# Half of the first head pairs of a decoder layer take another way into the score stacks

## What was changed

The first and second pair of the first batch stay with the selection matmuls. The third and fourth pair (odd slots of the stack tiles) go through memory: the odd partitions alone of the first key and query pieces are stored, and loaded back into the odd slots. Their norm rows are copied from `norm_pair` on chip by four small DMAs. The load of the second batch's rows is issued after the new stores. The odd slots are set to 1.0 at the start, and the memset of `k_stack` moves ahead of those of the placing tables. Twelve matmuls and four evictions go, and the order on TensorE, ScalarE and VectorE is closed up.

```diff
+            def odd_out(u):
+                cell = piece_dram[cell_of(0, u)].rearrange("a i p s -> p (a i) s")[1:P:2]
+                sp.wait_ge(piece1, u + 1)
+                sp.dma_start(cell[:, TOP_AT[u], :], piece[1:P:2, u, 0:1, :].bitcast(F32).to_broadcast([HALF, 2, S])).then_inc(piece_st[u], 16)
+                sp.wait_ge(rest_dve, u + 1)
+                sp.dma_start(cell[:, REST_AT[u], :], piece[1:P:2, u, 1:2, :].bitcast(F32)).then_inc(piece_st[u], 16)
+
+            def odd_load(u):
+                sp.wait_ge(ones_set, 4)
+                sp.wait_ge(piece_st[u], 32)
+                src = piece_dram[cell_of(0, u)].rearrange("a i (d z h) s -> z (a i d) h s", z=2, h=QUAD)
+                for z in range(2):
+                    sp.dma_start((k_stack, q_stack)[u][HALF * z:HALF * z + NORM, 1:QUAD:2, :].bitcast(F32), src[z][:, 1:QUAD:2, :]).then_inc(odd_ld, 16)
+
+            def odd_norms():
+                sp.wait_ge(ones_set, 4)
+                sp.wait_ge(norm_pair_set, 1)
+                for w, stack in enumerate((k_stack, q_stack)):
+                    for i in range(2):
+                        src, at = HALF * i + 32 * w, NORM + 2 * (1 - w) + i
+                        sp.dma_start(stack[at:at + HALF + 1:HALF, 1:QUAD:2, :].bitcast(F32),
+                                     norm_pair[src + 1:src + HC:2, :].bitcast(F32)).then_inc(odd_ld, 16)
+
+            odd_out(0)
+            odd_out(1)
             rows_in(1)
+            odd_norms()
+            odd_load(0)
+            odd_load(1)
             for u in range(2, 4):
                 top_out(0, u)
                 rest_out(0, u)
...
-                if first and p < HC // 2:
+                if first and p == 2:
+                    pe.wait_ge(odd_ld, 16 * 8)
+                if first and p < 2:
                     pe.wait_ge(placed_act, p + 1)
                     pe.wait_ge(placed_dve, p + 1)
...
             placed(1, 1)
             norms_first(1)
-            placed(2, 0)
             distances(0, 1, True)
-            placed(2, 1)
             x_transposed(1, 0, False)
-            placed(3, 0)
+            x_transposed(1, 1, False)
             distances(0, 2, True)
-            placed(3, 1)
-            x_transposed(1, 1, False)
             distances(0, 3, True)
...
             norm_1_first(1)
-            place(2)
-            exps(0, 1)
+            exps(0, 1, (0,))
             x_transposed(1, 0, True)
-            place(3)
-            exps(0, 2, (0,))
+            exps(0, 1, (1,))
             x_transposed(1, 1, True)
-            exps(0, 2, (1, 2))
+            exps(0, 1, (2,))
+            exps(0, 2)
...
             clamp(0, 0)
-            place(2)
+            x_split(1, 0, True)
             clamp(0, 1)
-            x_split(1, 0, True)
-            place(3)
             x_split(1, 1, True)
```

More of the change, by code:

```diff
@@ L179, in decoder_layer @@
         norm_first = sem("norm_first")
+        odd_ld = sem("odd_ld")
         norm1_first = sem("norm1_first")
@@ L322, in load @@
                 c = u // 2
-                if first and u == 2:
-                    sp.wait_ge(ones_set, 2)
                 if not first:
@@ L328, in load @@
                     sp.wait_ge(b_mm, H * (pb - 1) + HC * (c + 1))
-                sp.wait_ge(piece_st[u], 32 * (pb + c))
+                sp.wait_ge(piece_st[u], 32 * (pb + 1))
                 stack = (k_stack, q_stack)[u % 2]
@@ L416, in project @@
                 if pb == 1 and c == 0:
-                    pe.wait_ge((placed_act, placed_dve)[u], QUAD)
+                    pe.wait_ge((placed_act, placed_dve)[u], 2)
                 elif c == 1 and not alone:
@@ L886, in piece_1 @@
                 if first == 1:
-                    act.wait_ge(*(((k_placed, q_placed)[u], QUAD) if u < 2 else (piece_st[u], 32)))
+                    if u < 2:
+                        act.wait_ge((k_placed, q_placed)[u], 2)
+                    act.wait_ge(piece_st[u], 32)
                 elif first is None:
-                    act.wait_ge(piece_st[u], 32 * (pb - 1 + u // 2))
+                    act.wait_ge(piece_st[u], 32 * pb)
                 if u % 2 == 1:
@@ L958, in ctx_transposed @@
                 if first:
-                    act.wait_ge(k_placed, QUAD)
-                    act.wait_ge(q_placed, QUAD)
+                    act.wait_ge(k_placed, 2)
+                    act.wait_ge(q_placed, 2)
                 else:
@@ L1360, in rounded @@
                 return last
+            nc.vector.memset(q_stack[:, 1:QUAD:2, :].bitcast(F32), 1.0).then_inc(ones_set, 1)
             nc.vector.memset(q_stack[:, QUAD:H // 2, :].bitcast(F32), 1.0).then_inc(ones_set, 1)
@@ L1652, in _ @@
             pool.wait_ge(const_pool, 1)
+            g.memset(k_stack[:, 1:QUAD:2, :].bitcast(F32), 1.0).then_inc(ones_set, 1)
+            g.memset(k_stack[:, QUAD:H // 2, :].bitcast(F32), 1.0).then_inc(ones_set, 1)
             g.memset(placing[:].bitcast(F32), 0.0).then_inc(placing_clear, 1)
@@ L1668, in _ @@
             last.then_inc(placing_set, 1)
-            g.memset(k_stack[:, QUAD:H // 2, :].bitcast(F32), 1.0).then_inc(ones_set, 1)
             g.memset(v_sb[:], 0.0).then_inc(const_pool, 1)
```

## The program it belongs to

```python
B, S, E, H = 4, 512, 256, 16;  D = E // H            # 16 per head
qh, kh, vh = (heads(x @ W) for W in (Wq, Wk, Wv))
dist = maximum(q_norm - 2 * qh @ kh.T + k_norm.T, 0)
scores = where(triu(ones((S, S)), k=1), exp(-gamma[h] * D**-0.5 * dist), 0)
x = layernorm(x + (scores @ vh).reshape(B, S, E) @ Wo)
x = layernorm(x + (tril(ctx @ ctx.T)) @ x)
x = layernorm(fake_quant_fp8(x) @ fake_quant_fp8(weight).T + bias + x)
```

## Baseline

| | us |
|---|---|
| time, median of 3 runs (lowest to highest) | 224.02 (223.63 to 224.21) |
| time of the profiled execution | 224.24 |
| its span | 222.5 |
| TensorE matmuls busy | 201.4 (91%) |
| VectorE / ScalarE / GpSimd busy | 157.7 / 142.0 / 116.9 |
| loads `k_stack`, `q_stack` <- `piece_dram`, 384 KB each, median issue to landing | 5.6, 8.2 |
| stores of pieces, 512 KB and 256 KB, median issue to landing | 3.2, 2.9 |

### One profiled run, no edit

One profiled execution on the slowest core, in us unless ns is written; L12 is line 12 of the kernel. 1 busy time (PEld: TensorE's weight loads), 2 busy tenths in 40 slices (PEclk: granted clock), 3 DMA queues, 4 the chain that ended last, 5 costly groups with the idle time before them and its releaser, 6 DMA issues.

```text
span 222.5 us, 4091 instructions
## 1 busy us (share of the span) xinstructions
PE 201.4 (91%) x1429; PEld 138.8 (62%) x1429; DVE 157.7 (71%) x257; ACT 142.0 (64%) x233; POOL 116.9 (53%) x200
## 2 busy tenths in 40 slices
PE   6999989997999999999999999999999999969730
PEld 6755666756586566656865575668666747754220
DVE  3766774368837978774587968844899646779992
ACT  3787966789477596656766976477782910175073
POOL 7900463226933347636443386365579486341960
PEclk9999979999999999999999999999999999988996
DMA  5629995998992048967960699399300000000037
GB/s 177 222 95 290 174 212 192 281 212 280 175 187 75 3 187 228 200 247 140 156 100 0 239 230 281 115 177 158 58 1 1 3 0 3 0 0 0 0 113 264
DMA packets 16130, 30.46 MB, mean 137 GB/s; under 512 B 1616, under 2 KB 9168, under 8 KB 14768
## 3 DMA queue, kind: packets, MB, share of 16 engines
q1 hardware_dynamic: 15568, 29.70, 53.6%
q10 hardware_dynamic: 544, 0.52, 0.7%
HBM read 16.65 MB, written 13.11 MB: 134 GB/s over the span
## 4 chain that ended last, share of the span: by engine, by line
PE 64%; DVE 14%; ACT 10%; issue 5%; POOL 5%; ACTq 0%; DVEq 0%; POOLq 0%
PE o_ps L599 12%; PE s_ps L555 7%; PE m_ps L425 7%; PE m_ps L613 5%; PE m_ps L656 4%; PE m_ps L510 4%; DVE e_sb L1173 3%; DVE y L1508 2%; POOL e_sb L1568 2%; ACT e_sb L936 2%; PE z_ps L555 2%; PE m_ps L544 2%; PE o_ps L756 2%; PE m_ps L548 2%; PE m_ps L549 2%
## 5 line engine op out<-in xcount | busy, mean ns | idle before, releaser
L1568 POOL TENSOR_SCALAR_AFFINE_SELECT e_sb<-e_sb 128x384 f32<-128x384 f32 x64 | 47.6, 743 | 64.4 <-DVE e_sb L1173 64.4
L1173 DVE TENSOR_SCALAR e_sb<-e_sb,clamp_hi,clamp_lo 128x1280 f32<-128x1280 f32 x64 | 60.4, 979 | 26.0 <-ACT e_sb L936 25.9
L928 ACT ACTIVATE e_sb<-s_ps 128x1024 f32<-128x1024 f32 x32 | 33.1, 1036 | 11.3 <-PE s_ps L555 11.0
L599 PE MATMUL o_ps<-e_sb,v_sb 128*32 128x128 f32 (+3 forms) x512 | 38.4, 436 | 0.8 <-POOL e_sb L1571 0.8
L936 ACT ACTIVATE e_sb<-s_ps 128x1024 f32<-128x1024 f32 x32 | 33.6, 1049 | 0.0
L555 PE MATMUL s_ps<-q_stack,k_stack 52*128 52x512 f32 (+2 forms) x192 | 27.8, 353 | 1.6 <-ACT e_sb L936 1.0
L599 PEld LDWEIGHTS o_ps<-e_sb,v_sb 128*32 128x32 f32 x512 | 15.0, 109 | 21.7 <-issue 16.5
L555 PEld LDWEIGHTS s_ps<-q_stack,k_stack 52*128 52x128 f32 x192 | 18.9, 184 | 12.1 <-issue 7.5
L1571 POOL TENSOR_SCALAR_AFFINE_SELECT e_sb<-e_sb 128x128 f32<-128x128 f32 x64 | 22.7, 355 | 0.0
L555 PE MATMUL z_ps<-q_stack,k_stack 52*128 52x256 f32 x64 | 21.0, 328 | 0.2 <-ACT e_sb L932 0.2
L932 ACT ACTIVATE e_sb<-z_ps 128x512 f32<-128x512 f32 x32 | 19.5, 610 | 0.0
(11 more groups left out here) (249 smaller groups left out, 422.7 us busy)
## 6 DMA issues: line engine op xcount, KB each, us to landing
piece_dram<-piece SPq DMA_DIRECT2D x14, 512.0 KB, 3.2
k_stack<-piece_dram SPq DMA_DIRECT2D x14, 384.0 KB, 5.6
q_stack<-piece_dram SPq DMA_DIRECT2D x14, 384.0 KB, 8.2
piece_dram<-piece SPq DMA_DIRECT2D x14, 256.0 KB, 2.9
x2b<-in_x SPq DMA_DIRECT2D x4, 512.0 KB, 6.2
c_in<-in_ctx SPq DMA_DIRECT2D x4, 512.0 KB, 7.5
out_x<-x2b SPq DMA_DIRECT2D x8, 256.0 KB, 2.1
k_stack<-n_piece SPq DMA_DIRECT2D x28, 8.0 KB
```

The source lines that it names most:

```text
L599: last = mm(o_ps[32 * q:32 * q + 32, 0:w], v_sb[:, j, head(n), :], e_sb[:, slot, KEY_AT[j]:KEY_AT[j] + w], start=(g % 2 == 0 and j == 3), ...
L928: act_fn(e_sb[:, slot:slot + 2, 0:S], s_ps[0][:].rearrange("p (h s) -> p h s", h=2), ACT.Exp).then_inc(exp_done, 1)
L1173: nc.vector.tensor_scalar(e, e, clamp_hi[:, head(h):head(h) + 1], clamp_lo[:, head(h):head(h) + 1], ALU.min, ALU.max).then_inc(clamped, 1)
L1568: g.affine_select(out=blocks, in_=blocks, compare_op=ALU.is_gt, fill=0.0, base=0, pattern=[[0, 3], [-1, P]], channel_multiplier=1)
```

## Measured

Run time went up by 1.8%.

The kernel became slower: 227.59 us median (226.82 to 229.79, 4 runs) against 223.82 us (223.62 to 224.21) for the kernel before; the ratio is 1.0183, with a 95% interval of 1.0139 to 1.0228. The profiled execution took 228.0 us, its span is 226.3 us against 222.5.

A forecast was written before the change was run, and what follows sets the result against it. The prediction took ScalarE to bound the first score stage once TensorE lost some 3.3 us of placings. A gain of 0.4 us, with little given back to the clock, made 223.7 us, range 222.3 to 225.7.

The forecast's parts named there:

- TensorE saves twelve matmuls, but ScalarE paces the stage: First score stage: twelve placing matmuls leave TensorE, some 3.3 us, but the stage then runs on ScalarE; gain 0.4 us.
- That wait would end at 28.9 us, 0.4 earlier than before: TensorE's wait for ScalarE after the four first score products, ended at 29.32 before, would end at 28.9.
- 27.8 and 1: ScalarE after the norm eviction at 21.11: six exponentials (5.0 us), two transposed rows (1.1) to 27.8; then about 1 idle.
- The hand-over: First score stage: second transpose waits for VectorE's split of the first, behind a clamp; about 1 us of idle ScalarE.
- The clock would take back 0 to 0.8 us: TensorE idles some 4 us between 22 and 29, formerly 1.2; earlier lower clock costs 0 to 0.8, or wins up to 1.5.
- The odd rows would land in time, near 24 us: First batch: 768 KB of loads, issued from 16.8, take 4.1 us at 187 GB/s, land near 24, wanted at about 25.
- The step that failed: The second half's stores and loads move some 7 us back, to about 36, and are wanted near 39.
- The slower way that the prediction named: Odd rows land at 27 or second half after 39; TensorE waits 2 us, its clock falls: 225.8; slower by over 0.3%: 0.34.

## Review

### Why the prediction was wrong

It forecast 223.7 us with a range of 222.3 to 225.7; 227.59 was measured. The main cause of the outcome is the traffic of the odd rows (the third and fourth pair's, which now go through memory): their 1.5 MB of stores and loads in the first batch push the second batch's stack rows back in the DMA queues, so that the second batch's first scores start late however early TensorE is ready for them: at 60.83 to 63.25 us, behind a wait, in each of the five kernels that kept this traffic and the order of the queue, where they started at 59.10 before. With this traffic as the only one of three costs kept, the kernel took 228.53 us against 223.88 with none (before: 224.02), and TensorE waited 2.84 us at that place. With the traffic left out and all else as changed, the wait was gone and the kernel took 226.59 us. With 768 KB of other reads moved from ahead of these rows to behind them, and the traffic kept, the wait was gone too, at 226.33 us.

In the kernel after itself most of this is hidden: TensorE comes 2.9 us late to the second batch, by a new order of work, by a collision of GpSimd with VectorE and by a lower clock, and 0.62 us of wait are left. Both together are the 3.52 us by which the scores start later. So the three costs do not add up, and taking one back shows little of it.

- **TensorE saves twelve matmuls, but ScalarE paces the stage.** Right. TensorE's work there went, and the last wait of the stage still is one for ScalarE. With the traffic, the order and the collision all taken back, so that only the missing placings were left, the kernel took 223.88 us beside 224.01 for the kernel before: the work that went bought nothing that can be told from the noise, where 0.4 us was forecast.
- **That wait would end at 28.9 us, 0.4 earlier than before.** It ended at 30.40. (By the prediction's own terms, 27.8 and 1, it is 28.8.) Two terms were off. The hand-over (transposition, eviction, VectorE's split behind a clamp, second transposition) was put at 1 us of idle ScalarE: it was 0.49 and 1.05, and another 0.28 for a score matmul at the lower clock, 1.82 in all. And everything began 0.75 us late. Together these are 1.57 us, which is the 1.5 between 28.9 and 30.40. With the order as the only cost kept the kernel took 225.58 us, beside 223.88 with none.
- **The later start was missed altogether.** Moving the memsets on GpSimd was taken to be free. A memset of 1.81 us now ran beside VectorE's scaling of two columns, which took 1.53 us instead of 0.21, and the first query piece waited for it. With that memset put behind, the scaling took 0.17 us and the kernel 226.13 us; with the collision as the only cost kept it took 225.47. Not all of that is the later start: in the trace the second batch's scores are 1.35 us late, all of it in a stretch at the lower clock from 53.6 to 57.0 us. The Trainium skill, SBUF — State Buffer, section "SBUF: two separate sides", says that VectorE in a 2-port mode and GpSimd hold their shared pair of ports as "an exclusive lock, not a bandwidth split", for the whole instruction. The trace agrees with such a lock: the short operation ends at 12.55 us, just after the memset's 12.46. In which mode it ran, the profile does not show.
- **The clock would take back 0 to 0.8 us.** It came earlier, as feared: the lower level held from 27.5 to 34.4 us and not from 30.9. It also fell a second time, from 54.9 to 58.3, where before it was full; the context products that took 4.39 us from the weight transposition to the attention took 5.93, 1.54 more. The same gaps of 0.49 and 0.89 us stand ahead of them in both kernels, 1.3 us later after the change. In the profiled execution this loss hides most of the wait for the stacks, of which 0.62 us are left; with the order put back it did not occur, and the wait was 2.19 us. Filling TensorE's gaps of the first stage with matmuls whose result nobody reads kept the clock full until 31.9 us and made the kernel no faster, 230.05 us: TensorE was ready for the second batch 1.7 us earlier, but the wait grew to 2.95, and the clock was low behind it until 69.4 us.
- **The odd rows would land in time, near 24 us.** Right: the third pair's scores started at 26.02 right behind the transposition, and at 23.94 without a wait when the order was put back. The second half's rows were also there (wanted at 39, used at 41, no wait).
- **The step that failed** was the next one, and it was not made: the prediction had the second half's stores and loads move some 7 us back, held that against their own use, and stopped. The DMA engines had a share of 0.64 from 35 to 40 us before and 1.06 after, so that the queue had no idle stretch left ahead of the second batch's stacks: their first load was issued at 44.68 instead of 39.95, and their first scores started at 62.62 instead of 59.10. What filled that stretch were reads for later use (context, output weights, the third batch's rows), issued from 33.28 instead of 27.62 us behind the first batch's rows. The slower way that the prediction named had the odd rows or the second half come late, with 225.8 us; the rows that came late were the next batch's.

### What to carry to other kernels

Work that leaves a busy engine for the DMA queues has to be followed through the queue to its first idle stretch, past the transfers that it serves: the price is paid where the backlog meets the next wait, here 35 us later. When several delays stand beside one another, taking one back shows too little of each; keep each one alone as well. A wait of a busy TensorE can also cost more than its length: in the kernel with the traffic alone, 2.34 us of delay behind the wait had become 5.13 after a stretch at the lower clock. Moving a memset on GpSimd moves what it collides with on VectorE, so look at the neighbours of every operation that changes its time.

### What the runs showed of the hardware that was not expected

- A VectorE operation on 128x2 elements took 1.53 us beside a GpSimd memset, while the small reduction just before it (10.80 us), also beside that memset, took 0.19 us; in the kernel before, two small products and two reductions beside the same memset took 0.17 to 0.19 us.
- Behind the same two gaps of TensorE (0.49 and 0.89 us, ahead of the context products) the clock fell in some kernels and not in others, and how late they came does not tell which. The work behind the second gap began at 52.42 us in the kernel before, 52.54 with the later memset, 52.81 with all three taken back, 53.75 with the order alone and 54.50 without the odd rows' traffic, all with the full clock; it began at 52.62 with the collision alone, 53.67 with the reads moved behind and 53.70 in the kernel after, and there the lower level (1.2 GHz) cost 1.54 us of the 5.93 to the next attention product. What decides it stays open.
- TensorE's waits for the stacks of 0.62, 1.53 and 2.19 us were followed by the full clock. During those of 2.84 and 2.95 us (traffic alone, filled gaps) the clock fell, and it stayed at the lower level until 68.0 and 69.4 us.
- Loads of the stacks, with the DMA engines nearly fully busy (shares 1.01 and 0.89), moved 154 to 187 GB/s before (20 to 30 us), where the stretch of the stores (15 to 20 us, share 0.98) moved 336 GB/s. By these stretches, which also hold a few small DMAs, a byte loaded into the stacks costs the queue about twice what a stored one does; that is an estimate.
